# Softplus in one ScalarE function, means taken out of two weights, and a new layout of steps

## The chip, the core and the metric

The kernel runs on one core of a Trainium2 chip. The metric is the device time of one execution in microseconds; lower is better. The kernel before was timed three times: 2532.97, 2536.71 and 2538.55 us. The profiled execution took 2537.61 us, and its trace spans 2535.8 us of that.

Five engines of the core work side by side, each through its own instructions in a fixed order: TensorE (PE in the rows; PEld is its weight load), VectorE (DVE), ScalarE (ACT), GpSimd (POOL) and SyncE (SP, which issues the DMAs). They meet through semaphores: an instruction that waits holds up all that stand behind it on its engine.

## The reference

One block over x of 2 x 4096 tokens with 256 features, all in float32: a state-space layer, then a feed-forward layer, each behind a layer norm and added to its input.

```python
xn = layernorm(x); xz = xn @ W_in.T; x_path, z = split(xz)      # 512 each
x_path = silu(x_path); ssm = x_path @ W_x.T                     # 34 columns
dt  = softplus(dt_in * W_dt[:, 0] + b_dt)                       # tokens x 512
Bn, Cn = rmsnorm(B_raw + B_bias) * w, rmsnorm(C_raw + C_bias) * w
angles = cumsum(mean(dt)) * softplus(rope_freqs)                # then rope on Bn, Cn
dA = exp(A * dt); u = (1 - lam) * dt * dA * Bx_prev + lam * dt * Bx
h_t = dA_t * h_{t-1} + u_t;  y_t = sum_n h_t[n] * C_t[n]        # 512 x 16 states
y = (y + x_path * D) * silu(z)
x = x + layernorm(y @ W_out.T)                                  # the attention half's norm
h = layernorm(x); h = gelu(h @ q(W1).T + b1); h = layernorm(h)
x = x + layernorm(h @ q(W2).T + b2)                             # the last norm
```

q() rounds a weight to three values times a scale. The two norms that are added to x have no gain and no offset of their own.

## The kernel before

Tokens are taken in 16 chunks of 512, eight to each of the two sequences. The 512 inner features stand on 128 partitions in four blocks, m = 0 to 3, here called the quarters of a chunk; the 16 states are taken two at a time, as 8 pairs i. A chunk therefore has 32 steps, s = 8 m + i, and each step handles one pair of one block:

- ScalarE makes dA for the two states (`make_da`, L776) in PSUM banks, one step ahead of VectorE. There are three such banks.
- GpSimd makes u = w * B for both states in one multiply of 1024 columns (`make_u`, L1376), two steps ahead. For pair 7 TensorE makes u instead, so a quarter has 7 such multiplies.
- VectorE runs the two scans (`scan_pair`, L1079).
- The scanned states are multiplied by C. `DVE_PAIRS` says by quarter which pairs VectorE multiplies itself (L1087, two multiplies of 512 columns and two copies of one column); all others are one GpSimd multiply of 1024 columns (`make_p`, L1383), which waits for the scans.
- TensorE adds the products up over the states by transposes into one PSUM bank (`add_up`, L558).

u and the products stand in a ring of 7 slots. GpSimd's order is u(s+2), p(s), u(s+3), p(s+1) and so on; VectorE can thus be up to two steps ahead of it and never behind.

All other work of the chunk is laid between these steps by written tables: `FILLS` gives TensorE's step and one of the four spare PSUM banks (psum_f) for each matrix product, `ACT_AT`, `DVE_AT`, `POOL_AT` and `SP_AT` the steps of the other engines. A step below 0 belongs to the chunk ahead of its own: while a chunk is scanned, the next one is prepared, and steps over 31 finish the last one. An engine does its scan work of a step first and then what the tables put there, in the order of the code.

What the change and the prediction touch. **Softplus**: `softplus_a` and `softplus_b` (L852 to L866) take it as relu(v) + ln(1 + exp(-|v|)) in four ScalarE passes for each of the four blocks, the second half through a scratch PSUM bank ("sec"); `add_halves` on VectorE (L1212) adds the halves. **The attention half's norm**: `attn_stats` takes mean and variance on VectorE (L1047, L1052), `factors` the reciprocal root by Ln and Exp on ScalarE, `mean_factors` the offset on VectorE (L1060), `attn_norm` four ScalarE passes (L734), `attn_sum` the sum with x (L1198) and the statistics of the next norm. **The last norm** does the same with `hidden_out` (L1174), `last_stats`, `last_norm` and `last_sum` (L1185, one add of 1024 columns, both inputs in SBUF). **GpSimd's side tasks** for the next chunk are `norm_bc`, `scale_bc`, `angles`, `rope` and `one_minus_lambda`; `hidden_var` stands twice in a chunk. `prepare_ffn` on VectorE makes the rounded weights once, ahead of the first chunk.

ScalarE's functions come from table sets. Silu, Gelu and Sin each need a load of their own and one back, so a chunk has ten ACT_TABLE_LOADs.

## Time and profile before

| | |
|---|---|
| three timed runs | 2532.97, 2536.71, 2538.55 us |
| the profiled execution | 2537.61 us, span 2535.8 us |
| GpSimd busy | 2110.9 us, 83% of the span |
| TensorE busy | 2013.4 us, 79% |
| VectorE busy | 2000.3 us, 79% |
| ScalarE busy | 1716.1 us, 68% |
| mean granted TensorE clock | 0.928 of full speed |
| HBM traffic | 62 GB/s over the span |

Four engines share the load and none is full. The shares are means over a start of 112.7 us without scans, 16 chunks, and an end of 100.7 us behind the last scan, so what counts is who waits for whom inside a chunk. The chunk shown in the rows below is the one scanned from 1571.1 to 1718.1 us.

### The profile page before, as it was taken

Reading aid. Unit: us, or ns where it says so; the run is one execution under the profiler, and the core shown is the slowest. Engines: PE = TensorE matmul, PEld = TensorE weight load, DVE = VectorE, ACT = ScalarE, POOL = GpSimd, SP = SyncE. Lnnn points to the kernel's source line nnn. Section 1 sums busy time; section 2 is a strip of 40 time slices with the busy share of each in tenths; the row PEclk is TensorE's granted clock in tenths of the full one; section 3 lists DMA queues with packets and bytes.
Section 4 is the critical chain, followed back from the end, with each engine's and each line's share of the span. In section 5 each row is a group of like instructions: output and inputs, shape, how many; then the busy total and the mean of one; then the engine's idle time right before and its main releaser. Section 6 shows DMA issues by size and latency. Waiting matters only on the chain. (4 is left out here: it accounts for less than half of the span.)

```text
span 2535.8 us, 34194 instructions
## 1 busy us (share of the span) xinstructions
PE 2013.4 (79%) x11908; PEld 1656.8 (65%) x11908; DVE 2000.3 (79%) x3556; ACT 1716.1 (68%) x3002; POOL 2110.9 (83%) x1509
## 2 busy tenths in 40 slices
PE   3476788888888888888788888878888888888766
PEld 1355576676766767676676767666766767676654
DVE  3377979888797979879797887879788887978850
ACT  3265586867767686776768677776867777686543
POOL 0399989898998989998998989898898988989840
PEclk8687999999999999999999999999999999999888
DMA  2302103030300304030130403022030302103000
GB/s 73 112 23 89 54 14 137 1 134 17 119 33 30 122 1 134 18 132 19 41 110 1 134 17 134 17 71 81 1 134 17 134 17 90 62 2 133 9 17 9
DMA packets 71534, 158.37 MB, mean 62 GB/s; under 512 B 11584, under 2 KB 37696, under 8 KB 71104
## 3 DMA queue, kind: packets, MB, share of 16 engines
q1 hardware_dynamic: 71360, 156.18, 18.0%
q8 instruction: 94, 1.54, 0.2%
q14 instruction: 80, 0.66, 0.1%
HBM read 146.71 MB, written 9.44 MB: 62 GB/s over the span
## 5 line engine op out<-in xcount | busy, mean ns | idle before, releaser
L1376 POOL TENSOR_TENSOR ring<-ws_sb,bcb 128x1024 f32<-128x1024 f32 x448 | 1069.5, 2394 | 10.1 <-DMA bcb<-rows 10.1
L1383 POOL TENSOR_TENSOR ring<-ring,bcb 128x1024 f32<-128x1024 f32 x368 | 868.6, 2362 | 154.6 <-DVE state L1091 154.6
L776 ACT ACTIVATE psum_da<-dt,a_sb 128x512 f32<-128x512 f32 x896 | 596.7, 684 | 242.1 <-DVE ring L1079 206.5
L1079 DVE TENSOR_TENSOR_SCAN ring<-psum_da,state,ring 128x512 f32<-128x512 f32 x532 | 652.0, 1267 | 12.3 <-ACT psum_da L776 10.0
L558 PE MATMUL psum_y<-ident,ring 128*128 128x128 f32 x4096 | 558.1, 286 | 71.4 <-POOL ring L1383 71.1
L558 PEld LDWEIGHTS psum_y<-ident,ring 128*128 128x128 f32 x4096 | 501.5, 149 | 158.6 <-POOL ring L1383 84.6
L1079 DVE TENSOR_TENSOR_SCAN psum_da<-psum_da,state,ring 128x512 f32<-128x512 f32 x252 | 323.2, 1282 | 60.9 <-POOL ring L1376 59.7
L590 PE MATMUL psum_f<-h_t,w_sb 128*128 128x256 f32 x1024 | 266.8, 411 | 44.1 <-DVE dt L1212 22.8
L590 PEld LDWEIGHTS psum_f<-h_t,w_sb 128*128 128x128 f32 x1024 | 204.1, 208 | 79.0 <-DVE dt L1212 26.1
L600 PE MATMUL psum_f<-w_sb,wide 128*128 128x257 f32 x1024 | 242.1, 388 | 16.9 <-ACT wide L922 16.9
L600 PEld LDWEIGHTS psum_f<-w_sb,wide 128*128 128x128 f32 x1024 | 191.2, 193 | 46.6 <-ACT wide L922 21.5
L1079 DVE TENSOR_TENSOR_SCAN ring<-ring,state,psum_da 128x512 f32<-128x512 f32 x112 | 137.1, 1265 | 99.6 <-PE psum_da L542 50.3
L455 PE MATMUL psum_f<-w_in_sb,xn_t 128*128 128x512 f32 x256 | 158.7, 753 | 70.9 <-ACT zs L817 36.6
L1087 DVE TENSOR_TENSOR ring<-psum_da,bcb 128x512 f32<-128x512 f32 x288 | 196.3, 681 | 0.0
L913 ACT ACTIVATE wide<-psum_f,b_sb 128x256 f32<-128x256 f32 x256 | 106.6, 470 | 73.1 <-PE psum_f L590 72.9
L455 PEld LDWEIGHTS psum_f<-w_in_sb,xn_t 128*128 128x128 f32 x256 | 53.1, 230 | 119.3 <-issue 42.0
L446 PE MATMUL psum_f<-xn_t,w_in_sb 128*128 128x512 f32 x256 | 119.2, 610 | 12.3 <-DVE x L1198 10.1
L573 PE MATMUL psum_f<-w_out_sb,yg 128*128 128x256 f32 x512 | 114.7, 382 | 14.4 <-DVE state L1155 13.4
L573 PEld LDWEIGHTS psum_f<-w_out_sb,yg 128*128 128x128 f32 x512 | 96.0, 190 | 30.5 <-DVE state L1155 16.5
L800 ACT ACTIVATE wide<-wide 128x1024 f32<-128x1024 f32 x64 | 64.2, 1050 | 56.2 <-PE psum_f L600 56.2
L1079 DVE TENSOR_TENSOR_SCAN ring<-psum_da,ring 128x512 f32<-128x512 f32 x76 | 88.7, 1208 | 13.5 <-POOL ring L1376 11.1
L542 PE MATMUL psum_da<-bcb,yg 128*128 128x128 f32 x512 | 69.8, 289 | 29.5 <-ACT yg L794 28.7
(197 smaller groups left out, 3261.8 us busy)
## 6 DMA issues: line engine op xcount, KB each, us to landing
bcb<-rows SPq DMA_DIRECT2D x224, 512.0 KB, 5.7
x_in<-x SPq DMA_DIRECT2D x16, 512.0 KB, 5.3
bcb<-rows SPq DMA_DIRECT2D x32, 256.0 KB, 4.3
x<-x SPq DMA_DIRECT2D x16, 512.0 KB, 3.7
out<-x SPq DMA_DIRECT2D x16, 512.0 KB, 2.8
w_sb<-w SPq DMA_DIRECT2D x2, 1024.0 KB, 8.5
w_in_sb<-w_in SPq DMA_DIRECT2D x1, 1024.0 KB, 5.4
rows<-soft SPq DMA_DIRECT2D x16, 64.0 KB, 1.6
```

What stands on the lines that cost most here:

```text
L446: ins = e.matmul(ps[:, :], w_in_sb[:, i, m * P:(m + 1) * P], xn_t[:, i, :], start=i == 0, stop=i == KD - 1)
L455: ins = e.matmul(ps[:, :], xn_t[:, i, j * P:(j + 1) * P], w_in_sb[:, i, E:2 * E], start=i == 0, stop=i == KD - 1)
L558: ins = e.matmul(psum_y[:, j * P:(j + 1) * P], ring[:, p % RING, a, j * P:(j + 1) * P], ident[:, :], start=False, stop=i == NP - 1, is_tra ...
L573: ins = e.matmul(ps[:, j % 2 * DM:(j % 2 + 1) * DM], yg[:, m, j * P:(j + 1) * P], w_out_sb[:, m, :], start=m == 0, stop=m == KE - 1)
L590: ins = e.matmul(ps[:, a * HALF:(a + 1) * HALF], w1_sb[:, i, m * P:(m + 1) * P], h_t[:, i, half * HALF:(half + 1) * HALF], start=i == 0, s ...
L600: ins = e.matmul(banks[j][:, 0:DM + 1], hidden[:, m, j * P:(j + 1) * P], w2_sb[:, m, :], start=m == 0, stop=m == KH - 1, skip_group_check= ...
L776: e.activation(dst, dt_of(c, m), ACT.Exp, scale=a_sb[:, m, 2 * i + a:2 * i + a + 1]).then_inc(s_da, 1)
L913: ins = e.activation(hidden[:, m, :], ps[:, a * HALF:(a + 1) * HALF], ACT.Identity, bias=b1_sb[:, m:m + 1])
L1079: e.tensor_tensor_scan(dst, in0, in1, 0.0 if first(c) else state[:, m, n:n + 1], ALU.mult, ALU.add).then_inc(s_scan, 1)
L1087: e.tensor_tensor(ring[:, rs, a, :], da_bank(p, a)[:, :], bcb[:, n, 1, :], ALU.mult).then_inc(s_p_dve, 1)
L1376: e.tensor_tensor(ring[:, p % RING, :, :], wb, bcb[:, 2 * i:2 * i + 2, 0, :], ALU.mult).then_inc(s_u, 1)
L1383: e.tensor_tensor(ring[:, p % RING, :, :], ring[:, p % RING, :, :], bcb[:, 2 * i:2 * i + 2, 1, :], ALU.mult).then_inc(s_p_pool, 1)
```

## The change

Softplus becomes one ScalarE pass per block from a table set of its own: one load and one load back, all four blocks at one step. The scratch banks, the soft tile and `add_halves` go.

The two added norms lose their mean: the mean over the outputs is taken out of `w_out`, of `w2` and of the bias once, in `prepare_ffn`, by the new `centre`, so that each row of the product has mean 0. What is left is a mean square, which ScalarE takes by Square passes that sum along the row (`square_factors`); VectorE scales and adds to x in one instruction per 256 columns, reading PSUM. The last norm is done for each half of the tokens apart, and `hidden_out` writes back into its PSUM bank.

All tables of steps and banks are new. VectorE multiplies 10 pairs of a chunk in place of 9.

```diff
-DVE_PAIRS = ((3, 4), (2, 6), (4, 6), (1, 4, 5))
+DVE_PAIRS = ((1,), (2,), (2, 3, 4, 5, 6), (1, 4, 6))
...
-    "om": -10, "bc": -16, "scale_bc": -12, "angles": -13, "rope": -12, "hid0": 57, "hid1": 66,
+    "om": -11, "bc": -13, "scale_bc": -12, "angles": -12, "rope": -10, "hid0": 56, "hid1": 66,
...
+            def square_factors(of, lo, tiles):
+
+                total, rstd2 = square[of]
+                sl = slice(lo, lo + len(tiles))
+                for j, tile in enumerate(tiles):
+                    step(e.activation(junk[:, :], tile, ACT.Square, accum_out=total[:, lo + j:lo + j + 1]))
+                    after_step()
+                step(e.activation(total[:, sl], total[:, sl], ACT.Ln, scale=1.0 / DM, bias=eps_sb[:, 0:1]))
+                after_step()
+                e.activation(rstd2[:, sl], total[:, sl], ACT.Exp, scale=-0.5).then_inc(s_rstd[of], 1)
...
-            def softplus_a(c, m):
+            def softplus(c):
                 ps = after_full("dtp", c)
...
+                for m in range(KE):
+                    k = KE * c + m
+                    if k >= DT_SLOTS:
+                        w.wait_ge(s_da, 2 * NP * (k - DT_SLOTS + 1))
+                        wait_full(w, "dT3", (k - DT_SLOTS) // KE)
+                    ins = e.activation(dt_of(c, m), ps[:, :], ACT.Softplus, scale=w_dt_sb[:, m:m + 1],
+                                       bias=b_dt_sb[:, m:m + 1])
+                read(ins, "dtp", c)
+                e.preload_act_table_set(SCAN_TABLE)
...
-                    read(e.scalar_tensor_tensor(out=stage[:, jj, :], in0=ps[:, 0:DM], scalar=rstd2[:, jj:jj + 1],
-                                                in1=bias_w2[:, :], op0=ALU.mult, op1=ALU.add), name, c)
...
+                    ins = e.scalar_tensor_tensor(out=ps[:, 0:DM], in0=ps[:, 0:DM], scalar=rstd2[:, jj:jj + 1],
+                                                 in1=bias_w2[:, :], op0=ALU.mult, op1=ALU.add)
+                ins.then_inc(s_hid_out, 1)
+
+            def last_sum(c, half):
+                w.wait_ge(s_rstd["last"], 2 * c + half + 1)
+                for j in range(2):
+                    jj, name = 2 * half + j, f"dn{half}{'ab'[j]}"
+                    read(e.scalar_tensor_tensor(out=x2[:, jj, :], in0=psum_f[use[name, c][0]][:, 0:DM],
+                                                scalar=square["last"][1][:, jj:jj + 1], in1=x2[:, jj, :],
+                                                op0=ALU.mult, op1=ALU.add), name, c)
...
             def attn_sum(c):
-                w.wait_ge(s_normed["attn"], c + 1)
+                w.wait_ge(s_rstd["attn"], c + 1)
                 w.wait_ge(s_res_in, 16 * (c + 1))
...
+                for j in range(NJ):
+                    ps = psum_f[use[f"out{j // 2}", c][0]]
+                    ins = e.scalar_tensor_tensor(out=x2[:, j, :], in0=ps[:, (j % 2) * DM:(j % 2 + 1) * DM],
+                                                 scalar=square["attn"][1][:, j:j + 1], in1=x2[:, j, :],
+                                                 op0=ALU.mult, op1=ALU.add)
...
+            def centre(weights, parts):
+
+                after_step()
+                step(e.tensor_reduce(w_mean[:, 0:parts], weights, AX, ALU.add))
+                after_step()
+                step(e.tensor_scalar(w_mean[:, 0:parts], w_mean[:, 0:parts], 1.0 / DM, None, ALU.mult))
+                after_step()
+                return e.tensor_tensor(weights, weights, w_mean[:, 0:parts].unsqueeze(2).broadcast_to([P, parts, DM]),
+                                       ALU.subtract)
+
             def prepare_ffn():
+                w.wait_ge(s_const_ffn, CONST_FFN)
+                step(centre(w_out_sb[:, :, :], KE))
...
+                step(centre(w2_sb[:, :, 0:DM], KH))
+                centre(bias_w2[:, :].unsqueeze(1), 1).then_inc(s_ffn_ready, 1)
```

Three places where instructions stand otherwise. On GpSimd in the third quarter, between the mean square of B and C (ms) and the angles of the next chunk, the kernel before has three u multiplies (L1376) and three products (L1383):

```order
L1428 TENSOR_TENSOR ms<-bc_sq 128x8
L1376 TENSOR_TENSOR ring<-ws_sb,bcb 128x1024
L1383 TENSOR_TENSOR ring<-ring,bcb 128x1024
L1376 TENSOR_TENSOR ring<-ws_sb,bcb 128x1024
L1383 TENSOR_TENSOR ring<-ring,bcb 128x1024
L1376 TENSOR_TENSOR ring<-ws_sb,bcb 128x1024
L1383 TENSOR_TENSOR ring<-ring,bcb 128x1024
L1448 TENSOR_TENSOR ang<-cum_sb,freq_sb 128x32
```

In the changed kernel, where u is L1374 and a product L1381, the same place reads:

```order
L1426 TENSOR_TENSOR ms<-bc_sq 128x8
L1374 TENSOR_TENSOR ring<-ws_sb,bcb 128x1024
L1432 TENSOR_TENSOR bc<-bc,rms 128x64 x2
L1437 TENSOR_TENSOR bc<-bc,bc_norm_sb 128x128
L1446 TENSOR_TENSOR ang<-cum_sb,freq_sb 128x32
```

One u is left between them and no product: VectorE multiplies pairs 2 to 6 of that quarter, and the scaling of B and C now stands ahead of the angles.

On ScalarE at the end of the second quarter, where x is projected for the next chunk and the attention half is normed (da is L776), the kernel before has:

```order
L776 ACTIVATE psum_da<-dt,a_sb 128x512 x2
L825 COPY xn_t<-psum_f 128x512 x2
L776 ACTIVATE psum_da<-dt,a_sb 128x512 x2
L734 ACTIVATE psum_f<-psum_f,nmr_attn,rstd_attn 128x256 x4
L776 ACTIVATE psum_da<-dt,a_sb 128x512 x2
L741 ACTIVATE nmr_ffn<-mv_ffn,eps_sb 128x4
L743 ACTIVATE rstd_ffn<-nmr_ffn 128x4
L776 ACTIVATE ring<-dt,a_sb 128x512 x2
L845 ACT_TABLE_LOAD
L845 ACTIVATE xs_sb<-psum_f 128x512 x4
L846 ACT_TABLE_LOAD
L836 ACTIVATE stage<-x,nmr_ffn,rstd_ffn 128x256 x4
```

In the changed kernel (da is L794, Silu L857) the same stretch reads:

```order
L794 ACTIVATE psum_da<-dt,a_sb 128x512 x4
L749 ACTIVATE junk,sum_attn<-psum_f 128x256 x4
L751 ACTIVATE sum_attn<-sum_attn,eps_sb 128x4
L753 ACTIVATE rstd_attn<-sum_attn 128x4
L740 ACTIVATE nmr_ffn<-mv_ffn,eps_sb 128x4
L742 ACTIVATE rstd_ffn<-nmr_ffn 128x4
L857 ACT_TABLE_LOAD
L857 ACTIVATE xs_sb<-psum_f 128x512 x4
L858 ACT_TABLE_LOAD
L794 ACTIVATE ring<-dt,a_sb 128x512 x2
L848 ACTIVATE stage<-x,nmr_ffn,rstd_ffn 128x256 x4
L794 ACTIVATE psum_da<-dt,a_sb 128x512 x2
```

The Squares, their factors and the factors of the next norm now stand in one piece at step 13, directly ahead of the Silu loads.

On TensorE at the end of the third quarter, from the shifted sums of B times C (ncs: i_diff, ncb) and the transposed rows of B and C (rows_tm) to the second half's first product (h_t), the kernel before has:

```order
L496 MATMUL psum_f<-i_diff,ident 128x129
L497 MATMUL psum_f<-ncb,i_next 128x4
L498 MATMUL psum_f<-ncb,corner 128x4
L600 MATMUL psum_f<-w_sb,wide 128x257 x12
L558 MATMUL psum_y<-ident,ring 128x128 x8
L600 MATMUL psum_f<-w_sb,wide 128x257 x4
L558 MATMUL psum_y<-ident,ring 128x128 x8
L505 MATMUL psum_f<-ident,rows_tm 64x128 x4
L610 MATMUL psum_f<-ident,wide 128x128 x16
L590 MATMUL psum_f<-h_t,w_sb 128x256 x4
```

In the changed kernel, where the feed-forward products are L589 and L599 and the transposed squares L609:

```order
L599 MATMUL psum_f<-w_sb,wide 128x257 x12
L557 MATMUL psum_y<-ident,ring 128x128 x8
L599 MATMUL psum_f<-w_sb,wide 128x257 x4
L609 MATMUL psum_f<-ident,wide 128x128 x16
L589 MATMUL psum_f<-h_t,w_sb 128x256 x4
L557 MATMUL psum_y<-ident,ring 128x128 x8
L504 MATMUL psum_f<-ident,rows_tm 64x128 x4
L495 MATMUL psum_f<-i_diff,ident 128x129
L496 MATMUL psum_f<-ncb,i_next 128x4
L497 MATMUL psum_f<-ncb,corner 128x4
```

The rows and the shifted sums moved behind the whole down projection of the first half, its squares and the next up projection.

## Rows read from the trace of the kernel before

**Rows 1.** Windows: stretch, length, busy (instructions) of each engine, PEclk, DMA share, GB/s.

```profile
1571.10:1602.70 31.60, 27.19 (x170) 21.50 (x169) 29.39 (x54) 19.32 (x38) 28.18 (x16) 0.95 0.18 59
1602.70:1641.30 38.60, 33.59 (x168) 23.71 (x167) 37.11 (x69) 27.76 (x49) 33.95 (x15) 0.96 0.08 28
1641.30:1684.30 43.00, 33.57 (x223) 30.06 (x222) 28.67 (x46) 36.95 (x66) 37.65 (x49) 0.96 0.01 1
1684.30:1718.10 33.80, 28.89 (x189) 25.79 (x188) 29.73 (x54) 22.58 (x39) 32.32 (x18) 0.95 0.57 199
sum 147.00, PE 123.24 PEld 101.06 DVE 124.90 ACT 106.61 POOL 132.10; mean PE 30.81 PEld 25.26 DVE 31.23 ACT 26.65 POOL 33.02
...
694.20:841.20 147.00, 123.02 (x745) 101.76 (x744) 123.53 (x221) 106.61 (x188) 132.09 (x95) 0.95 0.20 65
```

**Rows 2.** GpSimd's multiplies in that chunk, by line: count, busy, mean ns, idle before.

```profile
L1376 POOL TENSOR_TENSOR ring<-ws_sb,bcb 128x1024 f32<-128x1024 f32 x28 | 66.9, 2397 | 0.0
L1383 POOL TENSOR_TENSOR ring<-ring,bcb 128x1024 f32<-128x1024 f32 x24 | 56.6, 2361 | 9.8 <-DVE state L1091 9.8
```

**Rows 3.** Waits: GpSimd in the chunk, VectorE in its third quarter; us, times, longest.

```profile
POOL ang L1448 <- DVE cum_sb L1231: 2.4, 1, 2.4
...
DVE psum_da L1079 <- POOL ring L1376: 4.5, 1, 4.5
```

**Rows 4.** Timeline at the residual add: start, us, engine, line, operation.

```profile
1604.80 1.28 ACT L817 ACT_TABLE_LOAD   x1
1605.34 2.79 DVE L1185 TENSOR_TENSOR x<-x,stage 128x1024 f32<-128x1024 f32 x1
1606.10 1.09 ACT L817 ACTIVATE zs<-psum_f 128x512 f32<-128x512 f32 x2
1607.01 3.32 POOL L1376 TENSOR_TENSOR ring<-ws_sb,bcb 128x1024 f32<-128x1024 f32 x1
```

**Rows 5.** VectorE in the chunk, by line.

```profile
L1087 DVE TENSOR_TENSOR ring<-psum_da,bcb 128x512 f32<-128x512 f32 x18 | 12.3, 681 | 0.0
L1185 DVE TENSOR_TENSOR x<-x,stage 128x1024 f32<-128x1024 f32 x1 | 2.8, 2793 | 0.0
L1212 DVE TENSOR_TENSOR dt<-dt,psum_f 128x512 f32<-128x512 f32 x4 | 2.7, 683 | 1.4 <-ACT psum_f L866 1.4
L1174 DVE SCALAR_TENSOR_TENSOR stage<-psum_f,rstd_hidden,bias_w 128x256 f32<-128x256 f32 x4 | 1.7, 476 | 2.4 <-ACT rstd_hidden L754 2.4
L1047 DVE BATCH_NORM_STATS2 stats_last<-stage 128x6 f32<-128x256 f32 x4 | 1.4, 413 | 0.1
```

**Rows 6.** ScalarE in the chunk, by line.

```profile
L852 ACT ACTIVATE soft<-psum_f,b_dt_sb,w_dt_sb 128x512 f32<-128x512 f32 x4 | 3.1, 772 | 0.0
L866 ACT ACTIVATE psum_f<-soft 128x512 f32<-128x512 f32 x4 | 2.4, 602 | 0.1
L890 ACT ACTIVATE dt_t<-psum_f 128x512 f32<-128x512 f32 x4 | 2.3, 588 | 0.7 <-PE psum_f L480 0.7
L890 ACT ACTIVATION_READ_ACCUMULATOR dt_t<-psum_f 128x1 f32 x4 | 0.8, 198 | 0.0
L734 ACT ACTIVATE stage<-stage,nmr_last,rstd_last 128x256 f32<-128x256 f32 x4 | 2.1, 590 | 0.7 <-DVE nmr_last L1060 0.7
```

**Rows 7.** Waits of ScalarE in the second quarter.

```profile
ACT nmr_ffn L741 <- DVE mv_ffn L1052: 3.3, 1, 3.3
ACT zs L817 <- PE psum_f L455: 3.1, 1, 3.1
```

**Rows 8.** Timeline of VectorE before the first chunk.

```profile
80.41 2.77 DVE L1279 TENSOR_TENSOR w_sb<-w_sb,wide 128x256 f32<-128x256 f32 x8
90.61 0.23 DVE L1225 TENSOR_TENSOR_SCAN before<-ones,before,dt_sum 128x4 f32<-128x4 f32 x1 [5.62 <-ACT dt_t L890]
```

**Rows 9.** Timeline behind the last scans: the last norm of chunk 14 to its store.

```profile
2449.64 1.40 DVE L1047 BATCH_NORM_STATS2 stats_last<-stage 128x6 f32<-128x256 f32 x4
2455.62 0.39 SPq L394 DMA_DIRECT2D out<-x  x1
```

More of the change, by code:

```diff
@@ L972, in scalar_program @@
                         hidden_factors(c, half)
+                for half in range(2):
+                    for c in due(s, ACT_AT[f"fac_last{half}"]):
+                        last_factors(c, half)
                 for c in due(s, ACT_AT["fac_bc"]):
@@ L1313, in vector_program @@
                     prepare_ffn()
-                for m2 in range(KE):
-                    for c in due(s, DVE_AT[f"dt{m2}"]):
-                        add_halves(c, m2)
                 for c in due(s, DVE_AT["ssm"]):
```

127 lines of the change are left out of this document (43 added, 84 removed), and 26 rows, old and new, of tables (ACT_AT, DVE_AT, FILLS).

## The prediction

> **What bounds the kernel now.** I read the windows first: one steady chunk, cut where VectorE starts the first scan of each quarter. The chunk takes 147.0 us, and another chunk reads the same to 0.01 us of GpSimd [rows 1]. GpSimd is busy for 132.1 of it, VectorE 124.9, TensorE 123.2, ScalarE 106.6. No engine is full, so the next view is who waits. GpSimd waits 9.8 us for VectorE's scans [rows 2] and 2.4 us for the running sum ahead of its angles [rows 3]; without these 12.2 it would need 134.8. The reader is to see that the load changes sides within a chunk. In the second quarter VectorE is busy for 37.1 of 38.6 us [rows 1] and GpSimd waits. In the third GpSimd does its side tasks and VectorE waits, 4.5 us at once for a u multiply [rows 3]. The ring lets the two slip against each other by two steps only, so a quarter lasts about as long as the larger of the two loads.
>
> To check that: GpSimd does 28 u and 23 products in a chunk (the 24th product in the rows is cut by the window's edge), 13, 13, 13 and 12 by quarter. At 2.36 us [rows 2] that is 30.7, 30.7, 30.7 and 28.3. What is left of 134.8, 134.8 - 66.9 - 23 x 2.36 = 13.6 us, is side tasks, of which I put 13.0 into the third quarter, where the table has them: 43.7. VectorE has 29.4, 37.1, 28.7 and 29.7 [rows 1]. The larger ones are 30.7, 37.1, 43.7 and 29.7, together 141.2; the measured 147.0 is 5.8 more.
>
> **GpSimd's part.** One product goes to VectorE: -2.36 us. The last norm's add goes: it reads two SBUF tiles, takes 2.79 us, and the u multiply beside it takes 3.32 instead of 2.36 [rows 4]; its successor reads PSUM and one SBUF tile, so 0.96 us of GpSimd comes back (at least 0, if the new adds disturb it as much). GpSimd then needs 134.8 - 2.36 - 0.96 = 131.5 us, the floor of a chunk. By quarter it has 14, 14, 10 and 12 multiplies: 33.0, 33.0, 23.6 + 13.0 = 36.6, and 28.3.
>
> **VectorE's part.** A pair more costs two multiplies of 0.68 us [rows 5]; the small copies and the reduction that it saves about cancel, so 1.4. First quarter: one pair less -1.4, the last norm's statistics go (four of 0.41, and as many short ones that I leave out: -1.7 [rows 5]), the next x's statistics come in from the second quarter (+1.7, the same shape), two adds of the last norm come in (+1.0 at 0.48 each, the row of the same instruction form): 29.4 becomes 29.0. Second quarter: one pair -1.4, attention statistics -1.7, x statistics -1.7, the add of 2.79 -2.8, and four scaled adds of 0.48 in place of two of 0.68 +0.5: 37.1 becomes 30.0. Third: four `add_halves` of 0.68 go, three pairs come, 28.7 - 2.7 + 4.2 = 30.2. Fourth: two scaled adds come, 29.7 + 1.0 = 30.7. The larger loads are now 33.0 (GpSimd), 33.0 (GpSimd), 36.6 (GpSimd) and 30.7 (VectorE): 133.3 us, 7.9 less than 141.2. This is where I expect the gain: less from work that goes than from the two engines being loaded at the same time.
>
> **ScalarE's part.** Softplus takes 16 passes now, eight at 0.77 (those that read scale and bias from SBUF) and eight at 0.60 or a little over [rows 6]: 11.0 us. Four passes are left. The trace shows no Softplus; one costs between 0.60 and the 2.74 of the four passes that it replaces. I take 0.77, the row with the same operands: 3.1 us, and two loads of 1.28 [rows 4]. Eight normalising passes of at most 0.59 go (-4.7), eight Square passes with a sum come. The nearest rows are a pass of 512 columns with a sum, 0.59 + 0.20 [rows 6], as the upper end and half its pass without the readout, 0.29, as the lower; I take 0.6, as each also waits for the one before: +4.8. ScalarE thus does some 5 us less in a chunk, from a place where it isn't the bound: nothing by itself.
>
> What matters is where it stands. In the second quarter ScalarE is busy for 27.8 of 38.6 us [rows 1], and its other time is waits, such as 3.3 for the next norm's statistics and 3.1 for z [rows 7]; it has no slack there. At step 13 the Squares, the wait for VectorE's adds and statistics, and Silu with its loads now stand in one piece, Softplus with two loads follows at step 15, and da for VectorE's next pairs is queued behind each. VectorE will be late at steps 15 and 17. GpSimd has 33.0 us of its own in that quarter and enters it some steps behind VectorE, so I let this cover it and price it at nothing; without the cover it is the last rival below.
>
> At the switch of tables the row shows a load of 1.28 us at 1604.80 and the next pass at 1606.10, 0.02 us after its end [rows 4]. The Trainium skill (ScalarE: Activation LUTs, What ACT_TABLE_LOAD costs) counts a drain of about 1.38 us on top, 2.66 us for a switch. By that rule the two new switches would cost ScalarE 2.8 us more in a chunk, and a chunk in which ScalarE bounds would be that much longer; by the row nothing comes on top, and I go by the row.
>
> **TensorE's part.** It keeps its products. Its 123.2 us fit under the new length, and the granted clock of 0.95 in the chunk [rows 1] should stay, as nothing makes it pause more. But the rows of B and C and the shifted sums now stand behind the first half's down projection, its squares and an up projection, and these wait for Gelu. VectorE's `lambda_matrices` waits for the shifted sums, and the scans from pair 26 on are queued behind it, for which GpSimd waits. The price lies between nothing (a step later than before) and 4.5, the longest wait of VectorE in that stretch so far [rows 3]; I take 2. SyncE's loads of the next B and C start two steps earlier in their table but follow the rows; they have several steps until the first u of the next chunk, so they cost nothing unless the rows are later still.
>
> **Start and end.** Ahead of the first chunk the means are taken out of w2 and the bias on VectorE, in the place where it waited for the rest of Softplus and the turns: from the last weight subtraction's end, 80.41 + 2.77, to the running sum at 90.61 there are 7.4 us [rows 8]. Two passes over 2304 columns at that subtraction's price, 2 x 2.77 x 2304/2048 = 6.2, take their place: -1.2; w_out's part stands while VectorE waits for ScalarE. I take -1, between +5 and -4. At the end, the last norm from its statistics to the store took 2455.62 - 2449.64 = 6.0 us [rows 9]; two Squares, two short passes and two adds take about 1.2 + 0.5 + 1.0 + 0.4 of waits = 3.1. It stands there twice in line, for chunk 14 and 15: -6. Together -7.
>
> **The sum.** A chunk: 133.3 + 5.8 (the part that the loads didn't explain before) + 2 = 141.1, say 141, 6 less than 147. Twelve of 16 chunks are like that one; the first two of each sequence and the last lack some of the work, and I give these four half, 3 each. 12 x 6 + 4 x 3 + 7 = 91, and 2537.6 - 91 = 2446.6, so 2447 us. The profiled execution lies 0.9 over the median of the timed runs.
>
> **Rivals.** First: only the removed work counts. All 12.2 us of waits stay, a chunk takes 131.5 + 12.2 = 143.7, and the gain is 12 x 3.3 + 4 x 2 + 7 = 55: 2483 us. For it: new waits at steps 15, 17 and 25 stand where old ones go. Against it: the second quarter's imbalance, 37.1 to 30.7, is gone in the counts.
>
> Second: the waits all but vanish, and a chunk comes to 133 us: 12 x 14 + 4 x 7 + 7 = 203, so 2335 us. For it: GpSimd leads in three quarters by 3 us or more. Against it: the three other engines would then be 90% busy and in order.
>
> Third: slower, as ScalarE becomes the bound at steps 13 to 16. If all its waits in the second quarter stay, it needs 38.6, plus Softplus 3.1 and loads 2.6, plus at most 0.8 (four Squares at 0.79 for four passes at 0.59): 45 us there, 12 more than the 33.0 in the sum. A chunk is then 139.1 + 12 = 151: 12 x 4 + 4 x 2 - 7 = 49 longer, 2587 us. It decides from about 41 us in that quarter (147 in all). The drain of the Trainium skill's page on tables would add its 2.8 us to this case. A Softplus that costs as much as the four passes, so that the function saves nothing, adds 8 us here too. Against it: VectorE filled 37.1 us there before, so ScalarE had time to wait.
>
> **Chances and range.** Forecast 0.55 (its own range 2415 to 2470), only the work 0.20, floor 0.10, ScalarE's chain 0.10, no change within 0.2% (what a measurement of this kernel can tell) 0.05. The range is 2380 to 2515: it leaves out the floor and ScalarE's chain. Faster 0.85 (forecast, work alone and floor), same 0.05, slower 0.10.
>
> **What would show it.** Right: a steady chunk of 139 to 143 us; GpSimd about 129.5 us busy and waiting less than 12; second quarter no longer VectorE's; the u multiply beside the last add at 2.36; Softplus rows near 0.77; `lam_w` waiting for TensorE. Wrong: ScalarE's wait for `mv_ffn` well over 3.3 with GpSimd waiting for the scans of pairs 15 to 17, a second quarter over 38, or a lower granted clock.

## The result and the profile after

The changed kernel takes 2603.36 us (median of four runs, 2562.39 to 2614.18), against 2534.84 us for the kernel before in the same measurement: a ratio of 1.0167, interval 1.0109 to 1.0226. A second set, six runs, gave 2609.24 us (2595.55 to 2623.08) and 1.0298 (1.0270 to 1.0325). It is slower, by 40 to 75 us; the forecast was 2447. The first ratio leaves out the two runs that lie more than 1.5% above the fastest of their kernel. The first trace is of a run of 2613.23 us, at the slow end of that spread; the second set's trace, of a run in the middle, is used beside it.

Windows of the changed kernel: two chunks in a row, cut at the first scan of each quarter as in [rows 1], with the same columns:

```profile
1470.60:1503.00 32.40, 25.13 (x152) 21.56 (x151) 28.78 (x53) 19.34 (x40) 32.23 (x17) 0.89 0.25 85
1503.00:1546.90 43.90, 36.47 (x179) 26.98 (x177) 38.13 (x51) 26.89 (x50) 33.73 (x16) 0.88 0.00 1
1546.90:1588.80 41.90, 36.28 (x231) 32.83 (x231) 30.42 (x53) 33.34 (x56) 32.54 (x47) 0.92 0.01 1
1588.80:1625.20 36.40, 28.90 (x185) 26.04 (x184) 30.39 (x55) 23.22 (x44) 30.28 (x16) 0.91 0.53 184
1625.20:1657.10 31.90, 25.88 (x153) 22.61 (x152) 28.76 (x53) 19.20 (x40) 31.56 (x17) 0.89 0.26 90
1657.10:1693.20 36.10, 34.36 (x183) 24.86 (x181) 29.36 (x50) 26.84 (x51) 34.38 (x16) 1.00 0.00 1
1693.20:1734.90 41.70, 34.27 (x228) 30.91 (x228) 30.22 (x51) 33.20 (x56) 32.52 (x47) 0.96 0.01 1
1734.90:1771.60 36.70, 29.20 (x186) 26.24 (x185) 30.54 (x55) 23.38 (x45) 30.41 (x16) 0.91 0.56 183
```

Two things stand here. Neighbouring chunks differ, 154.6 and 146.4 us, and the difference is the second quarter, 43.9 against 36.1, where VectorE is busy for 8.8 us more with one instruction more in the window. And even the shorter chunk is only 0.6 us under the 147.0 of [rows 1], though GpSimd has 3.2 us and VectorE 6.0 us less to do: its third and fourth quarter are 5 to 6 us longer than the loads that the forecast put there (36.6 and 30.7).

Lines of the changed kernel, the costly and the new ones (line, engine, operation, count | busy us, mean ns | idle before):

```profile
L1381 POOL TENSOR_TENSOR ring<-ring,bcb 128x1024 f32<-128x1024 f32 x352 | 830.4, 2363 | 237.9 <-DVE state L1090 237.8
...
L1059 DVE SCALAR_TENSOR_TENSOR nmr<-mv,rstd 128x4 f32<-128x4 f32 x16 | 106.9, 6683 | 0.6 <-ACT rstd L742 0.6
L1180 DVE SCALAR_TENSOR_TENSOR x<-psum_f,rstd_last,x 128x256 f32<-128x256 f32 x64 | 27.9, 478 | 17.8 <-ACT rstd_last L753 17.8
...
L867 ACT ACTIVATE dt<-psum_f,b_dt_sb,w_dt_sb 128x512 f32<-128x512 f32 x64 | 44.6, 778 | 1.4 <-PE psum_f L462 1.2
L867 ACT ACT_TABLE_LOAD x16 | 20.5, 1283 | 0.3
L749 ACT ACTIVATE junk<-psum_f 128x256 f32<-128x256 f32 x128 | 48.6, 380 | 54.8 <-DVE psum_f L1172 43.0 <-PE psum_f L572 9.3
L749 ACT ACTIVATION_READ_ACCUMULATOR junk<-psum_f 128x1 f32 x128 | 24.8, 193 | 0.0
```

The new work costs what the prediction said: Softplus 0.778 us a pass, a Square 0.380 + 0.193, a scaled add 0.478. The row that nobody counted is `mean_factors` of x: 128 x 4 elements, 6.7 us on average, 106.9 us in all.

Timeline around one of these products (start, us, engine, line, operation; in brackets the idle time before):

```profile
899.07 2.35 POOL L1374 TENSOR_TENSOR ring<-ws_sb,bcb 128x1024 f32<-128x1024 f32 x1
901.38 2.36 POOL L1381 TENSOR_TENSOR ring<-ring,bcb 128x1024 f32<-128x1024 f32 x1
902.30 10.70 DVE L1059 SCALAR_TENSOR_TENSOR nmr<-mv,rstd 128x4 f32<-128x4 f32 x1
903.71 2.35 POOL L1374 TENSOR_TENSOR ring<-ws_sb,bcb 128x1024 f32<-128x1024 f32 x1
906.03 2.35 POOL L1381 TENSOR_TENSOR ring<-ring,bcb 128x1024 f32<-128x1024 f32 x1
908.35 4.64 POOL L1374 TENSOR_TENSOR ring<-ws_sb,bcb 128x1024 f32<-128x1024 f32 x2
912.93 1.28 DVE L1078 TENSOR_TENSOR_SCAN psum_da<-psum_da,state,ring 128x512 f32<-128x512 f32 x1
920.22 2.36 POOL L1381 TENSOR_TENSOR ring<-ring,bcb 128x1024 f32<-128x1024 f32 x1 [7.24 <-DVE state L1090]
```

The product ends at 913.00, GpSimd's run of multiplies at 912.99. VectorE has put nothing in front of GpSimd meanwhile, so GpSimd then stands idle for 7.24 us. In both traces of the changed kernel all 19 products of 10 us or more end within 25 ns of a GpSimd multiply with nothing ready behind it, and 7.0 to 7.2 us of idle GpSimd follow. The other 11 that are hindered (1.2 to 1.95 us) end as exactly behind a multiply, but the first one that they meet.

In the kernel before the same product took 0.46 to 1.78 us, and all 15 that were hindered ended with the first multiply that they met, though GpSimd's next one followed without a pause:

```profile
1612.61 2.36 POOL L1376 TENSOR_TENSOR ring<-ws_sb,bcb 128x1024 f32<-128x1024 f32 x1
1614.48 0.51 DVE L1060 SCALAR_TENSOR_TENSOR nmr<-mv,rstd 128x4 f32<-128x4 f32 x1 [0.62 <-ACT rstd L743]
1614.92 2.36 POOL L1383 TENSOR_TENSOR ring<-ring,bcb 128x1024 f32<-128x1024 f32 x1
```

Waits of the changed kernel (us in total, times, longest):

```profile
POOL ring L1381 <- DVE state L1090: 237.8, 97, 7.2
DVE ring L1078 <- ACT ring L794: 143.4, 31, 7.1
ACT nmr_ffn L740 <- DVE mv_ffn L1051: 58.7, 16, 4.0
DVE lam_w L1114 <- PE psum_f L497: 52.6, 15, 6.3
```

The second is the other trail: VectorE waits 143.4 us for decays of the ring pairs (53.0 before).

### The profile page after: what moved, and what is told of

The parts are those of the page before. It is cut to its first block, busy times and chain, and to the rows that moved or that the text cites. A ratio compares the mean times of both kernels' runs of the same rounds, so it can differ in the third digit from the quotient of the medians.

```text
span 2611.1 us, 33883 instructions
## 1 busy us (share of the span) xinstructions
PE 2050.7 (79%) x11908; PEld 1728.2 (66%) x11908; DVE 2010.5 (77%) x3341; ACT 1652.9 (63%) x3002; POOL 2063.7 (79%) x1493
## 4 chain that ended last, share of the span: by engine, by line
DVE 23%; PE 22%; POOL 22%; ACT 19%; issue 13%; DMA 1%; SPq 0%; POOLq 0%; DVEq 0%; ACTq 0%
POOL ring L1374 11%; DVE ring L1078 9%; POOL ring L1381 9%; DVE psum_da L1078 5%; PE psum_y L557 5%; PE psum_f L589 5%; PE psum_da L541 2%; ACT psum_da L794 2%; PE psum_f L609 2%; DVE ring L1086 2%; ACT dt L867 2%; PE psum_f L454 1%; ACT junk L749 1%; ACT wide L926 1%; PE psum_f L599 1%
## 5 line engine op out<-in xcount | busy, mean ns | idle before, releaser
L1374 POOL TENSOR_TENSOR ring<-ws_sb,bcb 128x1024 f32<-128x1024 f32 x448 | 1054.8, 2363 | 9.6 <-DMA bcb<-rows 9.6
L1381 POOL TENSOR_TENSOR ring<-ring,bcb 128x1024 f32<-128x1024 f32 x352 | 830.4, 2363 | 237.9 <-DVE state L1090 237.8
L794 ACT ACTIVATE psum_da<-dt,a_sb 128x512 f32<-128x512 f32 x896 | 600.4, 686 | 388.4 <-DVE ring L1078 213.0
L557 PE MATMUL psum_y<-ident,ring 128*128 128x128 f32 x4096 | 591.2, 296 | 84.1 <-POOL ring L1381 83.9
L557 PEld LDWEIGHTS psum_y<-ident,ring 128*128 128x128 f32 x4096 | 529.3, 155 | 154.8 <-POOL ring L1381 93.2
L1078 DVE TENSOR_TENSOR_SCAN ring<-psum_da,state,ring 128x512 f32<-128x512 f32 x504 | 617.6, 1267 | 3.7 <-ACT psum_da L794 3.1
L1078 DVE TENSOR_TENSOR_SCAN psum_da<-psum_da,state,ring 128x512 f32<-128x512 f32 x280 | 359.6, 1284 | 14.7 <-ACT psum_da L794 14.7
L589 PE MATMUL psum_f<-h_t,w_sb 128*128 128x256 f32 x1024 | 266.9, 411 | 26.0 <-ACT h_t L878 18.7
L599 PE MATMUL psum_f<-w_sb,wide 128*128 128x257 f32 x1024 | 238.2, 389 | 26.8 <-ACT wide L926 26.8
L589 PEld LDWEIGHTS psum_f<-h_t,w_sb 128*128 128x128 f32 x1024 | 203.7, 208 | 60.3 <-ACT h_t L878 22.7
L599 PEld LDWEIGHTS psum_f<-w_sb,wide 128*128 128x128 f32 x1024 | 195.2, 194 | 57.8 <-ACT wide L926 30.3
L609 PE MATMUL psum_f<-ident,wide 128*128 128x128 f32 x512 | 79.9, 320 | 71.1 <-ACT wide L818 71.1
L609 PEld LDWEIGHTS psum_f<-ident,wide 128*128 128x128 f32 x512 | 68.0, 163 | 83.7 <-ACT wide L818 81.5
L454 PE MATMUL psum_f<-w_in_sb,xn_t 128*128 128x512 f32 x256 | 119.3, 598 | 0.1
L526 PE MATMUL psum_f<-lam_q,dt_t 128*128 128x128 f32 x512 | 83.2, 314 | 32.2 <-ACT dt L867 15.0
L1059 DVE SCALAR_TENSOR_TENSOR nmr<-mv,rstd 128x4 f32<-128x4 f32 x16 | 106.9, 6683 | 0.6 <-ACT rstd L742 0.6
```

What stands on the lines that cost most here:

```text
L454: ins = e.matmul(ps[:, :], xn_t[:, i, j * P:(j + 1) * P], w_in_sb[:, i, E:2 * E], start=i == 0, stop=i == KD - 1)
L557: ins = e.matmul(psum_y[:, j * P:(j + 1) * P], ring[:, p % RING, a, j * P:(j + 1) * P], ident[:, :], start=False, stop=i == NP - 1, is_tra ...
L589: ins = e.matmul(ps[:, a * HALF:(a + 1) * HALF], w1_sb[:, i, m * P:(m + 1) * P], h_t[:, i, half * HALF:(half + 1) * HALF], start=i == 0, s ...
L599: ins = e.matmul(banks[j][:, 0:DM + 1], hidden[:, m, j * P:(j + 1) * P], w2_sb[:, m, :], start=m == 0, stop=m == KH - 1, skip_group_check= ...
L609: ins = e.matmul(banks[j][:, SQ:SQ + P], hidden[:, m, j * P:(j + 1) * P], ident[:, :], start=False, stop=m == KH - 1, is_transpose=True, s ...
L794: e.activation(dst, dt_of(c, m), ACT.Exp, scale=a_sb[:, m, 2 * i + a:2 * i + a + 1]).then_inc(s_da, 1)
```

## The experiments

**e1, the product in columns.** Theory A is the product, theory B ScalarE's chain at steps 13 to 17 (the prediction's third rival).

```
-  e.scalar_tensor_tensor(out=nmr2[:, 1, :], in0=mv2[:, :, 0], scalar=-1.0, in1=rstd2[:, :], ...)
+  for j in range(NJ):
+      ins = e.tensor_scalar(nmr2[:, 1, j:j + 1], mv2[:, j, 0:1], rstd2[:, j:j + 1], -1.0, ALU.mult, ALU.mult)
```

> The changed kernel, with VectorE's one product of the means and the factors of x (and of the norm ahead of the second matrix pair) done as four products of one column each with the factor as a per-partition scalar, so that no instruction of it has two tensor operands in SBUF. Theory A (the 128x4 product waits until GpSimd's run of multiplies ends, 10 to 12 us in every second chunk): the product takes under 1 us in every chunk, the periods stop alternating between 147 and 156 us and all come to 146 to 148 us, the time falls by 8 to 9 chunks x 8 to 9 us = 60 to 80 us, to 2520 to 2545 us. Theory B (ScalarE's chain at steps 13 to 17 sets the period and the long product only lies beside it): the wait moves to the scan behind the product, the periods stay, 2590 to 2605 us.

Measured: 2549.63 us, 54 to 60 less than the two sets. Lines of this run, and two of its chunks in windows:

```profile
L1060 DVE TENSOR_SCALAR nmr<-mv,rstd 128x1 f32<-128x1 f32 x64 | 9.1, 205 | 0.6 <-ACT rstd L742 0.6
```

```profile
685.60:832.30 146.70, 122.61 (x743) 103.22 (x743) 118.21 (x213) 102.63 (x188) 128.81 (x93) 0.94 0.19 66
1569.30:1719.50 150.20, 126.84 (x744) 106.90 (x743) 118.48 (x213) 102.75 (x188) 128.78 (x93) 0.91 0.20 64
```

Theory A holds: no product over 0.21 us, and the second quarter is 36.1 us or less in every chunk. The time stays a little over the range given, as the period goes from 146.7 to 150.2 us in the second half of the run (last section). 16 us over the kernel before remain to be explained.

**e4, where the product stands.** x's statistics and factors go back to the step that they had in the kernel before.

```
-  "x_stats": -26,   "fac_x": -26
+  "x_stats": -23,   "fac_x": -23
```

> The changed kernel with x's statistics and x's factors back from step 6 to step 9 (-23), where the kernel before had them, directly ahead of the product; nothing else moved. Theory A in the form that the wait is as long as GpSimd's lead of queued multiplies when VectorE arrives: VectorE arrives some 2.8 us of statistics and 1 to 2 us of waiting for ScalarE later, the lead is shorter by that, the long products shrink from 10.7 to 3 to 7 us or go, 2530 to 2580 us. If only the operands matter and not the lead, the products stay at 10 us and the time at 2595 to 2610 us. Theory B expects no change from it: 2595 to 2610 us.

Measured: 2639.93 us. Both time ranges missed, and this teaches most about the stall:

```profile
L1059 DVE SCALAR_TENSOR_TENSOR nmr<-mv,rstd 128x4 f32<-128x4 f32 x16 | 99.8, 6235 | 36.4 <-ACT rstd L742 36.4
```

The products shrank to 6.3 to 7.1 us, as the lead predicts, yet now every chunk has one, the second quarter is 44 us, and GpSimd's idle time behind it is the same 7.0 to 7.2 us. The price isn't the product's length. It is the lead, the multiplies that VectorE's scans had made ready for GpSimd: whenever VectorE is held until these have run out, GpSimd waits for the next scan from the start. **e16:** the same test where every chunk has the stall, e4 with the products in columns as in e1.

> The kernel with x's statistics and factors back at step 9 (2640 us, a product of 6.3 to 7.1 us in every chunk) and, in addition, the products in columns. It is the test of theory A without the spread of the changed kernel, since there every chunk has the long product. Theory A: the second quarter falls from 44 to 36 us in every chunk, the time by 80 to 95 us, to 2545 to 2560 us. If the place of the statistics, and not the product, is what costs there: 2600 to 2640 us.

Measured: 2570.37 us, 70 less than e4, where 80 to 95 were expected; the second quarter falls to 38.1, not 36. Theory A's sign and most of its size; the later statistics cost 20 us by themselves.

**The spread.** The changed kernel again, unchanged.

> The changed kernel as it is, again, since its runs spread over 52 us (2562 to 2614) and its one trace is of the slowest kind. Theory A: the spread is the number of chunks with the long product, each 7 to 9 us over 2545 to 2550 us (products in columns); in this trace the time less 8 us for each long product comes to 2540 to 2555 us. If the spread has another source (TensorE's clock alone), the number of long products is again eight or nine whatever the time.

Measured: 2609.24 us. Its trace has ten long products, the first set's nine. Over the 2550 us of the columns that is 5.8 us for each product here and 7.0 in the first trace; the 8 us of the expectation were too much. The trace with more long products is the faster one, by 5 us, so that the spread of the runs is the number of stalls isn't shown.

**e5, the decays that stand behind table loads.** In e1, ScalarE and VectorE at step 21 (timeline):

```profile
784.88 1.28 ACT L926 ACT_TABLE_LOAD   x1
786.17 2.00 ACT L926 ACTIVATE wide<-wide 128x1024 f32<-128x1024 f32 x2
788.19 1.28 ACT L928 ACT_TABLE_LOAD   x1
789.48 1.28 ACT L932 ACT_TABLE_LOAD   x1
790.77 0.26 ACT L932 ACTIVATE sc<-rem 128x64 f32<-128x64 f32 x1
791.05 1.28 ACT L933 ACT_TABLE_LOAD   x1
792.34 1.34 ACT L794 ACTIVATE ring<-dt,a_sb 128x512 f32<-128x512 f32 x2
...
793.10 1.28 DVE L1079 TENSOR_TENSOR_SCAN ring<-ring,state,psum_da 128x512 f32<-128x512 f32 x1 [6.53 <-ACT ring L794]
```

GELU and the sines, 7.4 us with four loads, now stand in one step, ahead of pair 23's decay; in the kernel before the sines were at step 20 and pair 22 stood between them. The edit, on top of e1's columns, issues a decay one step early:

```
+  DA_EARLY = (15, 23)
-  if live(now) and s + 1 < NCH * STEPS:
+  if live(now) and s + 1 < NCH * STEPS and q + 1 not in DA_EARLY:
       make_da(s + 1)
+  if live(now) and q + 2 in DA_EARLY and q + 2 != 15:
+      make_da(s + 2)
   ...
+  if live(now) and q + 2 in DA_EARLY and q + 2 == 15:     # behind fac_attn, ahead of fac_ffn
+      make_da(s + 2)
```

> The changed kernel with the products in columns, and the decays of pairs 15 and 23 issued earlier on ScalarE: pair 15's ahead of the factors of the second norm (where ScalarE stands idle 3.7 us for VectorE's statistics) instead of behind the Silu block, pair 23's at step 21 ahead of GELU and the sines instead of behind them. Theory B2 (with the long product gone, ScalarE's blocks of table loads hold these two decays, VectorE waits 3.0 us at pair 15 and 6.5 us at pair 23, and the lead lost there returns as GpSimd's waits of 2.9 and 3.0 us at steps 29 and 0): those waits go, the period falls from 146.7 to 150.2 us to 140 to 144 us, 2550 - 16 x 4 to 6 = 2455 to 2490 us. Rival (the wait for TensorE at lam_w, 3.5 us, and GpSimd's own waits for lam_e and the sines take its place): period down by 0 to 2 us, 2520 to 2545 us.

Measured: 2474.52 us, ratio to the kernel before 0.9772 (0.9748 to 0.9796). It beats both kernels, and nothing tried on top of it did better. Timeline of e5 at step 21, and the windows of that chunk:

```profile
914.85 1.33 ACT L795 ACTIVATE ring<-dt,a_sb 128x512 f32<-128x512 f32 x2
...
918.77 2.45 DVE L1084 TENSOR_TENSOR_SCAN ring<-ring,state,psum_da 128x512 f32<-128x512 f32 x2 [0.34 <-PE psum_da L542]
...
924.97 1.28 DVE L1084 TENSOR_TENSOR_SCAN ring<-psum_da,state,ring 128x512 f32<-128x512 f32 x1 [3.56 <-ACT psum_da L795]
```

```profile
818.00:849.90 31.90, 25.81 (x152) 22.48 (x152) 28.74 (x54) 19.19 (x40) 31.64 (x17) 0.89 0.26 86
849.90:884.80 34.90, 33.16 (x174) 23.96 (x173) 28.90 (x57) 26.88 (x50) 34.66 (x16) 1.00 0.01 1
884.80:925.00 40.20, 33.98 (x220) 30.48 (x219) 30.40 (x52) 31.92 (x54) 30.19 (x39) 0.92 0.01 1
925.00:961.30 36.30, 30.04 (x201) 26.81 (x200) 30.51 (x54) 24.41 (x46) 32.44 (x24) 0.95 0.53 184
```

VectorE's wait at pair 23 is 0.34 instead of 6.53; 3.56 of it come back at pair 24, whose decay is behind the same block now. **e12** has `DA_EARLY = (23,)` alone, to tell which of the two decays it was.

> The changed kernel with products in columns and only pair 23's decay issued early (pair 15's stays behind the Silu block). Together the two were worth 75 us. If the block of GELU and sines ahead of pair 23 is the loss (VectorE's wait of 6.5 us there): 2475 to 2495 us. If pair 15's wait of 3.0 us weighs as much: 2505 to 2530 us.

Measured: 2486.22 us. Pair 23 gives 63 us, pair 15 another 12. So the place that rival 3 named (steps 13 to 16) carries the small part. The traces show where: a steady chunk is 146.7 us in e1's first half, 143.6 in e12 and 143.4 in e5, so pair 23 is worth some 3 us in each and pair 15 next to nothing. The rest is third quarters at a lower granted clock: six chunks of e1 have one of 45 us (0.85), three of e12 one of 42.4 (0.84), e5 has none. That the early decays prevent them is not shown.

**c1**, a control: the early decays of e5 without the columns.

> The changed kernel with its product of means and factors as it stands (128x4, two operands in SBUF) and only the decays of pairs 15 and 23 issued early. If the two losses are separate (theory A and theory B2 add): 75 us less than the changed kernel, 2520 to 2535 us, with long products of 10 us still there. If the lead that VectorE wins by the early decays only lengthens GpSimd's run, so that VectorE's product waits for it again: products of 10 us in every chunk and 2560 to 2605 us.

Measured: 2551.27 us, over 2521.17 to 2571.71, between the two cases; the trace (a run of 2534 us) has six products of 10.7 to 12.3 us, 0.5 to 1.9 us in the rest, and one of the second norm's products at 5.2. By the medians the early decays bring 52 to 58 us here and 75 with the columns. The two losses are separate ones, as both are there by themselves, but with runs 50 us apart it stays open whether they add.

**c2**, the other control: the same edit in the kernel before, `DA_EARLY = (22, 23)`.

> Control: the kernel before with only the decays of pairs 22 and 23 issued one step earlier, ahead of its sines and GELU blocks, where VectorE waits 4.2 and 3.6 us for them. If ScalarE's blocks cost the kernel before as much as the changed one: the period falls from 147.0 to 141 to 144 us, 2460 to 2500 us, and this loss was already in the times that the prediction started from. If VectorE's own work (123 us, with the Softplus additions and three norms' statistics around it) or GpSimd's 132 us set the quarter: 2520 to 2535 us.

Measured: 2534.86 us, ratio 0.9994 (0.9983 to 1.0005). The expectation misread one wait: pair 22's scan stands 4.5 us for GpSimd's u multiply, as [rows 3] has it, whatever its decay does, and the wait at pair 23 moves on to pair 24, where GpSimd ends it:

```profile
1684.90 2.46 DVE L1082 TENSOR_TENSOR_SCAN ring<-psum_da,state,ring 128x512 f32<-128x512 f32 x2 [3.25 <-POOL ring L1379]
```

There GpSimd, with its side tasks, is as late as ScalarE, so an earlier decay gains nothing. The 63 us are a loss of the changed kernel, not one that both had.

**e6, e7 and e9: what holds the rest.** e6 is e5 with TensorE's squares and an up projection behind the shifted sums, e7 is e6 with pair 17's decay early and lq3 in another bank, e9 is e5 with lambda's exponential two steps earlier.

```
e6  -  "sq0": 55,   ("up10", 55, 0),   ACT_AT "up10": 56
e6  +  "sq0": 56,   ("up10", 56, 0),   ACT_AT "up10": 57
e7  -  ("lq3", 15, 0)   DA_EARLY = (15, 23)
e7  +  ("lq3", 15, 2)   DA_EARLY = (15, 17, 23)
e9  -  "lam": -11
e9  +  "lam": -13
```

> The run before (decays of pairs 15 and 23 early) and, in addition, TensorE's transposes of the first half's squares and the first product of the second half back from step 23 to step 24, behind the turned rows and the shifted rows that lam_w is made of, with ScalarE's move of that product one step later, behind the decay of pair 26. Theory: VectorE's wait at lam_w (3.5 us) and the late decay of pair 26 go, another 1 to 3 us per chunk, 2430 to 2475 us. If GpSimd sets the period by then (128.8 us of work and some 12 us of waits for ScalarE's factors): no change against the run before within 10 us.

> The run before and, in addition, pair 17's decay issued at step 15 ahead of Softplus and its two table loads, and TensorE's lq3 in bank 2 (as in the kernel before) instead of bank 0, where it waits until Softplus has read the projection. If the Softplus block (1.3 + 2.8 + 1.3 us in one piece) is what holds VectorE at step 17: its wait of 3.3 us there goes and GpSimd's 1.7 us with it, 10 to 30 us less than the run before. If pair 18's decay is late next, behind the same block, or ScalarE now stands waiting for a bank: within 10 us of the run before.

> The version with products in columns and pairs 15 and 23 early (2474.5 us), with ScalarE's exponential of the four lambda values two steps earlier (step 19 as in the kernel before, instead of 21), since GpSimd waits 2.3 us for it in every chunk. If GpSimd (128.8 us of work and 14.4 us of idle time per chunk) sets the period: 143.4 - 2.3 = 141.1 us, 2474 - 35 = 2435 to 2450 us. If its next waits (for the sines, 2.5 us, behind it) or VectorE take the gain: 2465 to 2478 us.

Measured: 2478.94, 2478.05 and 2475.20 us, all level with 2474.52. In e9 GpSimd's wait for lambda went and its wait for the sines behind it rose from 2.5 to 4.7 us. **e13**, on top of e9, puts the sines ahead of GELU.

```
+  if half == 0:
+      for c in due(s, ACT_AT["sines"]):
+          sines(c)                       # no load of SCAN_TABLE behind it
   for c in due(s, ACT_AT[f"gelu{half}"]):
       gelu(c, half)
```

> The version with products in columns, pairs 15 and 23 early and lambda's exponential at step 19 (2475 us), with ScalarE's sines ahead of GELU in step 21 and the table load between them left out: GpSimd has its angles ready at 916.2 us of that profile, 0.5 us before ScalarE comes to GELU, and now waits 4.7 us per chunk for sines that stand behind GELU's 4.6 us. If GpSimd sets the period: 143.4 us less 2 to 4.7 us, 2400 to 2445 us. If VectorE or TensorE sets it (GELU and the second matrix product 1.5 us later): 2465 to 2485 us.

Measured: 2521.29 us, 46 more than e9 and outside both ranges. In its trace, of the fastest of its runs (2502.35 us), the first chunks have e9's period of 143.4 us, with the third quarter 1.4 us shorter and the fourth 1.5 longer; from the tenth on it is 146.8, the fourth quarter then 40.9. GpSimd's wait for the sines is gone, but VectorE waits behind GELU's later end (timeline of e13, an early chunk):

```profile
935.51 0.16 DVE L1169 COPY mv_hidden<-psum_f 128x1 f32<-128x1 f32 x1 [2.57 <-PE psum_f L610]
...
939.60 1.13 DVE L1122 SCALAR_TENSOR_TENSOR lam_w<-psum_f,om,i_next 128x129 f32<-128x129 f32 x4 [3.47 <-PE psum_f L498]
```

In e5 these two waits are 0 and 1.31. So in these chunks the fourth quarter hangs on the path through GELU, the down projection, its squares and the shifted sums: GELU later by one load and the sines gave back all that the third quarter had won. Why it grows again at the tenth chunk isn't settled. **e14** and **e15** move second products from GpSimd to VectorE, on top of e13.

```
e13    DVE_PAIRS = ((1,), (2,), (2, 3, 4, 5, 6), (1, 4, 6))
e14    DVE_PAIRS = ((1,), (2, 4), (2, 3, 4, 5, 6), (1, 4, 6))
e15    DVE_PAIRS = ((1, 4), (2, 4), (2, 3, 4, 5, 6), (1, 4, 6))
```

> The run before with the second product of pair 12 moved from GpSimd (2.36 us) to VectorE (3.28 instead of 2.45 us per pair): GpSimd's work 128.8 to 126.4 us, VectorE's 118.2 to 119.0 us. If GpSimd sets the period: 20 to 38 us less than the run before; if VectorE's lead is what is short: 0 to 15 us more.

> The run before with the second product of pair 4 moved to VectorE as well. If GpSimd still sets the first quarter (32.0 us busy of 31.9 us): 10 to 35 us less than with pair 12 alone; if VectorE or ScalarE's decays for the longer held banks are late by then: the same or more.

Measured: 2546.54 and 2552.68 us, 25 and 31 more than e13, the first more than either case allowed. GpSimd's load isn't what sets the period in this order.

**e3, Softplus alone** in the kernel before: `softplus(c)` in place of `softplus_a`, `softplus_b` and `add_halves`, at step -17; all else as it was.

> The kernel before with only softplus done by the one function (its four scratch banks and VectorE's four additions gone, two table loads more per chunk); norms, tables and pairs as before. ScalarE is freed by 11.0 - 3.1 - 1.3 = 6.6 us per chunk and VectorE by 4 x 0.68 = 2.7 us, both in steps 15 to 19. If VectorE sets the third quarter (prediction's reading): 16 x 2 to 2.7 = 30 to 45 us less, 2490 to 2505 us. If those steps are set by GpSimd or TensorE: 2525 to 2540 us. If the two table loads push the decays of steps 16 and 17 late: 2545 to 2560 us.

Measured: 2519.49 us, ratio 0.9946 (0.9927 to 0.9965): 14 us less, between the first two cases. Its trace shows that little of this is VectorE's 2.7 us: most of its steady chunks take 146.8 us, for 147.0. The first scan stands at 105.0 us for 115.2, so most of the gain is ahead of the first chunk, where the prediction gave Softplus nothing.

**e8** adds the columns of e1 to e3, **e11** the early decays of c2 to e8.

> The kernel before with Softplus alone (2519 us) and all four products of means and factors in columns. There the products of x's norm take 0.5 us, those of the second norm 1.8 us, against 0.15 us unhindered. Theory A (two tensor operands in SBUF wait for GpSimd's multiply): both shrink to 4 x 0.07 us, 1.5 us per chunk of VectorE in the stretch that it sets: 0 to 25 us less, 2495 to 2518 us. If their length there is not the port, they stay as long: 2515 to 2525 us.

Measured: 2501.30 us, 18 less than e3. The 128x4 products took 1.75 and 0.64 us there, the columns 4 x 0.2 us as rows that overlap: theory A at work in the schedule before, too.

> The kernel before with Softplus in one function, products in columns (2501 us), and the decays of pairs 22 and 23 one step earlier. The norms keep their means. If the early decays are worth here what they are in the changed kernel (4 to 5 us per chunk): 2425 to 2450 us, and the norms' part of the change is not needed for the best time. If GpSimd's 132.1 us plus its waits set it: 2470 to 2500 us.

Measured: 2509.96 us, 9 more than e8 and outside both ranges: as in the kernel before, nothing to gain there.

**e2, both simplifications in the old tables**: FILLS, PE_AT, POOL_AT, SP_AT and DVE_PAIRS of the kernel before, with

```
   ACT_AT   "fac_attn": 44, "fac_last0": 59, "fac_last1": 68, "soft": -17, "g2": 28
   DVE_AT   "last_sum0": 59, "last_sum1": 69       FILLS  ("gt2", 28, 3)
```

> Both simplifications (Softplus in one function, the two norms without a mean) in the tables and VectorE's pairs of the kernel before: only the steps that the new pieces need are set (squares of the residual norm at step 12 of the chunk, the last norm's two halves at steps 27 and 5, one gated block one step later). If the new tables are what loses (theory C, of which A is the largest part): the removed work counts, 2470 to 2525 us, and the products of x's means stay under 2 us. If the new pieces themselves load ScalarE at steps 13 to 17 (theory B): 2560 us or more with the old tables too.

Measured: 2586.10 us, inside theory B's range but not by its mechanism: the second quarter, where steps 13 to 15 lie, takes 36.7 us, no more than before. The products stay short (0.2 to 2.3 us) and the third quarter is shorter than before (41.0 us). What lengthens the chunk to 150.1 is the first quarter, 35.3 us for 31.6 to 33.3, and the fourth, 37.1 for 33.7. In the first, TensorE waits 6.0 us for a bank of the last norm, which the new form holds until the sum has been made; the fourth is not explained. The old tables don't fit the new pieces, so this run says nothing on the pieces alone.

## Why the prediction was wrong

- **Loads: right for VectorE, not for GpSimd's quarters.** VectorE's quarters were to be 29.0, 30.0, 30.2 and 30.7 us and are 28.8, 29.4, 30.2 and 30.5 (chunk without the long product). GpSimd is busy for 128.9 us, about 129.5 forecast; no u multiply takes 3.3 us any more, for one in each of 14 chunks before. But by quarter it has 31.6, 34.4, 32.5 and 30.4 us where 33.0, 33.0, 36.6 and 28.3 were put. The 13.0 us of side tasks in the third quarter are 10.6 in the windows of the kernel before and 11.6 in these; its 43.7 there was more than the quarter's 43.0 us, and [rows 1] has GpSimd busy for 37.65. So 36.6 us of GpSimd was not a load that this quarter has.
- **ScalarE's prices: right.** 0.778 for 0.77, a Square 0.57 for 0.6, two loads of 1.283. The pass behind a load starts 0.01 us after its end (784.88 + 1.28 and 786.17 in e1's timeline), as in [rows 4]. The Trainium skill (ScalarE: Activation LUTs, What ACT_TABLE_LOAD costs) counts a drain of about 1.38 us on top of a load; these rows do not bear it out.
- **Start and end.** First scan at 110.2 us for 115.2: 5.0 less, where -1 between +5 and -4 was forecast. 95.1 us behind the last scan for 100.7, as forecast (-6).
- **VectorE's part, second quarter (37.1 to 30.0): the first failed step.** It counted x's statistics as moved and left the product that stands behind them at its old length, 0.5 us in that chunk, with no term for a longer one. The product reads two tiles in SBUF. The prediction priced just this kind of contention once, on GpSimd's side, for the last norm's add against a GpSimd multiply. The other side, VectorE held by GpSimd, was in the kernel before too (0.5 and 1.8 us products, 2.2 at most), but there it ended with the multiply in progress. In the changed kernel 19 of 30 products were held until GpSimd ran dry; why the new order of steps brings that isn't shown. Price: 54 to 60 us by e1, and a second quarter of 43.9 us for the 33.0 in the sum. The Trainium skill (SBUF — State Buffer, SBUF: two separate sides) states that of a VectorE instruction with two SBUF inputs and a GpSimd instruction that reads SBUF the one that starts first gets the shared ports for its whole instruction, and the other fully blocks. The traces agree and show more, a block over four or five instructions (10.7 us over 2.36 us multiplies).
- **The add of 2.79 us** was read in one chunk. In the trace of the kernel before it takes 2.7 to 2.8 us in five of 14 chunks and 1.2 to 1.6 in the others (the second chunk of [rows 1] has VectorE busy for 1.4 us less), so in most chunks there was less for VectorE to lose than the sum has.
- **ScalarE's part, "price it at nothing": the second.** VectorE was late at pairs 15 and 17, as said, and GpSimd's cover did hold there for most: 12 us by e5 against e12. But the step looked at Silu and Softplus and not at step 21, where the new table puts the sines beside GELU: 63 us by e12, with the share of the clock as said there.
- **The sum, "133.3 + 5.8 + 2": the third.** It carried the 5.8 us between the loads and the chunk over unchanged. With both losses taken out (e5) a chunk is 143.3 us, not 141: 10.0 over the loads of 133.3 where 7.8 were allowed. The first two quarters keep to the rule of the larger load (31.9 and 34.9 us, GpSimd busy for 31.6 and 34.7 of them); the third (40.2) and fourth (36.3) don't, as no engine is busy for more than 34 of them. e13 shows the path behind GELU as one that holds the fourth; what else does is open. 2.3 us in twelve chunks are about the 27 us from 2447 to 2474. That e5 lands inside the forecast's range is no proof of the sum: its chunk, with GpSimd idle for 14.4 us, is nearer to the first rival, only the removed work (143.7 us, 2483), than to the forecast's.
- **TensorE's part.** `lam_w` waits 52.6/16 = 3.3 us a chunk for the forecast's 2, within its bounds on average (longest 6.3). In e5 it is 24.7 us in all; e6 brings it to 6.2 and gains nothing. The granted clock was to stay at 0.95: it is 0.94 in the shorter chunk shown and 0.90 in the longer.
- **The rivals.** Rival 3 gave 2587 us, near the time, by a mechanism that isn't it: ScalarE is busy 26.9 of 43.9 us in the long second quarter, and the loss there is VectorE's. Two of the signs named as wrong came up: a second quarter over 38, from the product, and a granted clock of 0.89, whose cause is open. The third did not: ScalarE's wait for `mv_ffn` is 3.7 us on average (58.7/16), for 3.3.

## What to carry to other kernels

Before a schedule is evened out, list VectorE's instructions with two SBUF tensors: each is a point at which VectorE can be held until the run of GpSimd's work ends, and the price is the work that it had made ready for GpSimd, however small the instruction. Give one operand as a per-partition scalar (64 of 64 at 0.2 us in e1) or from PSUM (the last norm's scaled adds, 0.48 us). And count table loads per step, not per chunk: two functions in one step of an in-order engine put all their loads ahead of the next step's first instruction, which may be the one that another engine waits for.
